# One proportional interleaving list in place of four hand-written ones, in a two-layer language-model tower

## The chip, the cores and the metric

The kernel runs on one core of a Trainium2 chip. The number that counts is the device time of one execution, in microseconds. Below, PE is the matrix engine (PEld its weight loads), DVE the vector engine, ACT the scalar engine with its function tables, POOL the general engine, SP the engine that issues most DMAs.

## The reference

The input is 16 sequences of 256 token numbers. Everything is 256 wide. Two layers follow each other, each an attention-like part and a part of experts:

```python
h = W_E[x] * 16
h = h + L0_attn(layernorm(h))    # RWKV time mix (a scan over time) and channel mix
h = h + L0_ffn(layernorm(h))     # 8 dense experts: gelu(x W1[e] + b1[e]) W2[e], weighted by a top-2 softmax
h = h + L1_attn(layernorm(h))    # RWKV wkv with running maximum: k = x Wk', v = r = x Wr'
h = h + L1_ffn(layernorm(h))
```

The scan of L1_attn keeps two sums and a running maximum per channel:

```python
q = max(pp, u + k);  y = (exp(pp-q) a + exp(u+k-q) v) / (exp(pp-q) b + exp(u+k-q))
pp' = max(pp + w, k);  a, b = exp(pp+w-pp') a + exp(k-pp') v,  exp(pp+w-pp') b + exp(k-pp')
out = (sigmoid(r) * y) @ Wo'
```

L1_ffn begins with a causal attention of 16 heads of width 16 (queries and keys normalised per head), adds it, and then computes four experts of different make: `e0` (up, gelu, down), `e1` (a product of two ups, one of them through silu, then down), `e2` (three layers with gelu and a down), `e3` (down, gelu, up, gelu, out), weighted by a normalised top-2 softmax.

## The kernel before

The 4096 tokens are 8 tiles of 512 (two sequences each). A first function does the embedding and the layer-0 attention of all tiles, some 400 us. Then `phase_bc` does the 8 dense experts of layer 0 (the "dense" part of a tile), the layer-1 attention and causal attention (its "front") and the four layer-1 experts. All products take their operands as sums of a high and a low half in bf16, in three products (high by high, high by low, low by high).

The work of `phase_bc` runs in ten orders, 0 to 9, one behind the other. In order i PE does the dense part of tile i, the front of tile i-1 and the experts of tile i-2 (order 2, and 3 to 6, which the text calls the steady orders); order 1 has no experts, order 7 leaves its experts out, order 8 has the front of the last tile with the experts of two tiles and no dense part, order 9 has only experts. Within an order two kinds of work are braided into one list of tokens:

- Units, the fill. `U` and `D` (text: u:5, d:5) are the up and down products of one 128-wide slice of a dense expert; `I`, `O` and `G` are slices of the layer-1 experts (text: e2_l1.2 is the third slice of that layer; O are the downs, G the gated expert). An up unit is six matmuls of 128x512 into one of two accumulators; ACT reads it with gelu (line 1679) and copies the high half (line 1681), DVE subtracts to get the low half (line 2069), and the down unit needs both halves. The order of the units among themselves is fixed by a plan.
- Front tokens, a long chain with little in it that can run beside itself. `f0`, `f1` are the normalised input's transposes; `f1x` splits them on ACT (lines 1526 and 1527; POOL line 1487 makes the low halves); `f2` is key and receptance on PE; `f2x` evacuates them on ACT (lines 1557 to 1561). The recurrence runs on DVE: A0 and A1 (running maxima, line 1808), Ra, Rb, Rc (sums, a reciprocal at line 1851), with exponentials Rx on ACT (line 1568) and the gates Zx, Z; `f5` is the output product (PE line 2186) and `f5d`, `g5`, `f6`, `f6x` the norm and transposes behind it. Q0 to Q3 are queries, keys and values, Qx their evacuations, X the inverse roots (ACT line 1598, a table of its own), K their use on DVE, T and Tx the transposes (PE line 2258), m0 to m5 maxima of scores, j and N their negatives. Then come eight groups of heads: Sa and Sb the two halves of the scores (PE line 2299), E their exponentials (ACT line 1625), Wa and Wb weights on DVE, V the values (PE lines 2324 to 2327). O is the output, f13, g13, b0, y0, b1, b1x the norm in front of the experts, r1 their logits. r2x and r2 are the gates (softmax, top 2) of the tile before.

Every engine walks the same list of tokens from left to right (`go` and `run`, lines 1298 to 1315) and does its own part of each token; semaphores do the rest. So the place of a token sets the place of its instructions in the queue of each engine: an ACT instruction of `f2x` stands behind the gelu of each unit that is ahead of `f2x` in the list.

The lists of orders 1 to 8 come from four written tables, ORDER_1 (order 1), ORDER_STEADY (2 to 6), ORDER_7 and ORDER_LAST (8). In a table a name is a front token, and `+n` stands for the next n units of the plan; `Plan.braid` (line 1039) expands it. Order 0 and order 9 do not use a table. In order 1, the tokens C0 to C13 split pieces of expert weights on DVE.

ACT needs a table for its functions: gelu, the exponentials and the roots are in different ones, and each change shows as an ACT_TABLE_LOAD in the trace.

Of the kernel before, what the change touches and what calls it, by code (L numbers as in the profile page):

```python
# [13 lines left out]
BATCH, SEQ, D = 16, 256, 256  # L14
# [22 lines left out]
E0, H0 = 8, 1024  # L37
# [94 lines left out]
def phase_a(nc, c):  # L132
# [765 lines left out]
ORDER_1 = (  # L898
# [5 lines left out]
    "V5 +1 Wb6 Sa7 E7 +2 Sb7 Wa7 V6 +1 Wb7 C13 +1 V7 O1 +2 f13 f13x +3 g13 +2 b0 y0 +4 b1 +3 b1x r1").split()  # L904

ORDER_STEADY = (
# [5 lines left out]
    "E7 +2 Sb7 Wa7 V6 +2 Wb7 +5 V7 O1 +3 f13 f13x +5 g13 b0 +6 y0 b1 +1 b1x +2 r1").split()  # L912

ORDER_7 = (
# [5 lines left out]
    "Wb7 +1 V7 +1 O1 +2 f13 f13x +2 g13 b0 +5 y0 +1 b1 +1 b1x +2 r1").split()  # L920

ORDER_LAST = (
# [5 lines left out]
    "+3 b1 b1x +3 r1").split()  # L928

# [1701 lines left out]
```

## Time and profile before

Three executions took 2783.86 to 2784.35 us, median 2784.08. The profiled execution took 2783.86 us; its span is 2782.1 us.

| view of the profile | value |
| --- | --- |
| PE, PEld busy | 2649.8 us (95%), 1822.9 us (66%) |
| DVE, ACT, POOL busy | 1914.4 us (69%), 1849.0 us (66%), 367.0 us (13%) |
| mean granted clock of the core | 0.99 of full speed |
| order 1 on PE | 580.0 to 814.2 us |
| orders 2 to 6 | five of about 289.9 us each, order 3 from 1104.2 to 1394.1 us |
| order 7, order 8 | 2263.9 to 2494.5, 2494.5 to 2708.5 us |
| chain that ended last | PE 70%, ACT 7%, DVE 5%, issue 3% |

How to read it: the page gives busy times and shares over the whole span; a windows view gives them for one stretch, so that a stretch's length less PE's busy time is PE's idle time there. In a timeline a row is one instruction or several alike, with the idle time ahead of it in brackets and the instruction that ended it. A row with x6 holds six instructions, and since matmuls overlap, the distance from start to start is their cost, not the sum of their lengths.

### The profile page before, as it was taken

The numbers are of one execution on the slowest core, as the hardware profiler recorded it, in microseconds if no ns is written. First come the engines' busy times: TensorE is split into PE (matmuls) and PEld (weight loads), VectorE is DVE, ScalarE is ACT, GpSimd is POOL, SyncE is SP. The second block draws the span as 40 slices with busy tenths as digits, with TensorE's granted clock in tenths as the row PEclk, the third lists the DMA queues.
The fourth block names the chain that finished last, engine by engine and source line by source line (L and its number), as shares of the span: only waits on it lengthen the run. The fifth ranks groups of instructions, "written<-read, shape, count | busy, mean of one in ns | idle before, by whom it ended". The sixth has DMA issues, their size and how long they took to land.

```text
span 2782.1 us, 54669 instructions
## 1 busy us (share of the span) xinstructions
PE 2649.8 (95%) x21702; PEld 1822.9 (66%) x22016; DVE 1914.4 (69%) x4037; ACT 1849.0 (66%) x2877; POOL 367.0 (13%) x408
## 2 busy tenths in 40 slices
PE   3999979999999999999999999999999999999998
PEld 1666646666776677667766776677667766774665
DVE  5888855678767565766576657666666668668774
ACT  3777756656776676767676766676667666776744
POOL 4766530001010001000000001000100010011010
PEclk8999989999999999999999999999999999999999
DMA  2010135533342213221222222222222122211012
GB/s 70 24 32 27 51 120 209 182 135 133 116 148 76 84 67 105 76 93 66 98 91 86 77 81 90 93 69 81 97 88 82 66 84 84 77 62 31 28 34 78
DMA packets 59612, 235.86 MB, mean 85 GB/s; under 512 B 6696, under 2 KB 25184, under 8 KB 40800
## 3 DMA queue, kind: packets, MB, share of 16 engines
q1 hardware_dynamic: 57824, 228.14, 23.6%
q0 software_dynamic: 1536, 4.20, 0.5%
q8 instruction: 177, 2.90, 0.4%
q14 instruction: 75, 0.61, 0.1%
HBM read 200.57 MB, written 31.72 MB: 83 GB/s over the span
## 4 chain that ended last, share of the span: by engine, by line
PE 70%; ACT 7%; DVE 5%; issue 3%; POOL 1%; DMA 1%; DVEq 0%; SPq 0%; ACTq 0%
PE c_down L2432 20%; PE up L2417 19%; PE up L2164 12%; PE c_down L2489 4%; PE c_front L2173 2%; ACT L1679 2%; ACT g L1679 2%; PE c_front L2299 1%; PE c_front L2303 1%; PE c_front L2186 1%; ACT c_room L1568 1%; PE c_front L2276 1%; PE c_front L2258 1%; PE c_front L2164 1%; PE c_front L2301 1%
## 5 line engine op out<-in xcount | busy, mean ns | idle before, releaser
L2069 DVE TENSOR_TENSOR c_lo<-g,c_hi 128x512 bf16<-128x512 f32 x720 | 488.3, 695 | 263.8 <-ACT c_hi L1681 252.3
L1679 ACT ACTIVATE g<-up,b 128x512 f32<-128x512 f32 x508 | 347.8, 685 | 408.0 <-PE up L2417 390.5
L1681 ACT ACTIVATE c_hi<-g 128x512 bf16<-128x512 f32 x688 | 433.3, 630 | 24.6 <-PEq L139 2.7
L2432 PE MATMUL c_down<-ring,c_hi 128*128 128x256 bf16 x2048 | 352.5, 275 | 11.5 <-DVE c_lo L2069 6.6
L2417 PE MATMUL up<-xT,c_ring 128*128 128x512 bf16 x1437 | 349.7, 380 | 7.3 <-ACT g L1679 1.9
L2417 PE MATMUL up<-xT,ring 128*128 128x512 bf16 x1416 | 343.9, 380 | 9.2 <-ACT g L1679 4.0
L2432 PE MATMUL c_down<-c_ring,c_hi 128*128 128x256 bf16 x2048 | 347.3, 273 | 0.1
L2432 PE MATMUL c_down<-ring,c_lo 128*128 128x256 bf16 x1024 | 281.2, 275 | 0.0
L2432 PE MATMUL c_down<-c_ring,c_lo 128*128 128x256 bf16 x1024 | 279.1, 273 | 0.0
L2432 PEld LDWEIGHTS c_down<-ring,c_hi 128*128 128x128 bf16 x2048 | 198.6, 98 | 73.3 <-issue 10.3
L2417 PEld LDWEIGHTS up<-xT,c_ring 128*128 128x128 bf16 x1536 | 147.3, 98 | 141.1 <-ACT g L1679 3.7
L1487 POOL TENSOR_TENSOR c_xlo<-room,c_xhi 128x512 bf16<-128x512 f32 x48 | 59.4, 1255 | 1362.7 <-ACT c_xhi L1527 1362.7
L2417 PEld LDWEIGHTS up<-xT,ring 128*128 128x128 bf16 x1506 | 143.7, 98 | 141.3 <-ACT g L1679 5.5
L2432 PEld LDWEIGHTS c_down<-c_ring,c_hi 128*128 128x128 bf16 x2048 | 198.3, 98 | 55.7 <-issue 0.5
L1679 ACT ACTIVATE g<-up 128x512 f32<-128x512 f32 x176 | 104.7, 595 | 121.1 <-PE up L2164 119.6
L2164 PE MATMUL up<-c_hi,c_ring 128*128 128x512 bf16 x584 | 145.8, 380 | 3.9 <-ACT g L1679 1.5
L1625 ACT ACTIVATE c_room<-c_front 128x384 f32<-128x384 f32 x256 | 115.9, 490 | 48.6 <-PE c_front L2303 43.5
L2059 DVE SCALAR_TENSOR_TENSOR h<-c_down,c_gates,h 128x256 f32<-128x256 f32 x256 | 106.0, 477 | 55.3 <-PE c_down L2432 55.2
L1958 DVE CAST room<-c_room 128x384 bf16<-128x384 f32 x256 | 80.2, 355 | 89.5 <-PE c_front L2327 88.0
L1933 DVE TENSOR_REDUCE c_mx<-c_front 128x2 f32<-128x512 f32 (+1 forms) x192 | 118.0, 684 | 33.3 <-PE c_front L2278 31.7
L1961 DVE TENSOR_TENSOR room<-c_room,room 128x384 bf16<-128x384 f32 x256 | 130.8, 553 | 0.0
L2299 PE MATMUL c_front<-room,c_kz 128*128 128x256 bf16 (+1 forms) x512 | 119.4, 246 | 6.9 <-ACT c_room L1625 5.6
(404 smaller groups left out, 5657.3 us busy)
## 6 DMA issues: line engine op xcount, KB each, us to landing
ring<-kept_dense SPq DMA_DIRECT2D x56, 1024.0 KB, 4.8
c_ring<-kept_dense SPq DMA_DIRECT2D x56, 1024.0 KB, 4.8
c_ring<-kept_experts SPq DMA_DIRECT2D x57, 512.0 KB, 3.3
room<-in_WB SPq DMA_DIRECT2D x16, 1024.0 KB, 6.9
c_ring<-kept_experts SPq DMA_DIRECT2D x23, 384.0 KB, 3.4
kept_dense<-ring SPq DMA_DIRECT2D x8, 1024.0 KB, 4.8
kept_dense<-c_ring SPq DMA_DIRECT2D x8, 1024.0 KB, 4.8
c_ring<-in_WC SPq DMA_DIRECT2D x9, 512.0 KB, 4.7
```

Of the source, the lines that this page charges most:

```text
L1625: act.activation(pf[:, n % PB, :], fb[n % 2][:, 0:3 * P], ACT.Exp).then_inc(p_f.sem, 1)
L1679: act.activation(g[:, h % 4, :], ub[n % 2][:, :], ACT.Gelu, bias=bias).then_inc(g_ready.sem, 1)
L1681: act.activation(hi14[:, a, :], g[:, h % 4, :], ACT.Copy).then_inc(hi_ready.sem, 1)
L1933: dve.tensor_reduce(o, fb[n % 4][:, :].rearrange("p (h k) -> p h k", k=w), AX.X, ALU.max).then_inc(mx_ready.sem, 1)
L1961: dve.tensor_tensor(pl[:, n % PB, :], pf[:, n % PB, :], ph[:, n % PB, :], ALU.subtract).then_inc(p_lo.sem, 1)
L2059: dve.scalar_tensor_tensor(c.h[:, at], ob[s // 2][:, (s % 2) * D:(s % 2 + 1) * D - lo], w(s), c.h[:, at], ALU.mult, ALU.add).then_inc(used ...
L2069: dve.tensor_tensor(lo14[:, a, :], g[:, h % 4, :], hi14[:, a, :], ALU.subtract).then_inc(lo_ready.sem, 1)
L2164: m = pe.matmul(bank[:, :], w(wp, k, e * P, P), xs[xp][:, k, :], start=(j == 0 and k == 0), stop=(j == 2 and k == kc - 1))
L2299: pe.matmul(bank[:, lo:lo + w], kz[h % 2][:, h // 2, ks_:ks_ + P], qT[:, h // 2, qs_:SEQ], start=True, stop=False, skip_group_check=True)
L2417: last = pe.matmul(ub[n % 2][:, :], r[:, wp, o + q * P:o + (q + 1) * P], xT[:, xp, q, :], start=(m == 0 and q == 0), stop=(m == 2 and q == ...
L2432: m = pe.matmul(bank, (hi14, lo14)[xp][:, a, s * P:(s + 1) * P], r[:, wp, o + KC * P:o + CHUNK], start=(k == 0 and n == 0 and s % 2 == 0), ...
L2489: m = pe.matmul(ob[s // 2][:, (s % 2) * D:(s % 2) * D + DZ], (hi14, lo14)[xp][:, a, s * P:(s + 1) * P], E(plan, wp, name, k, 0, DZ), start ...
```

## The change

The four tables go. One list, ORDER_F, gives the front tokens with weights between them (`+2.6`, `+5`), written out partly by three small functions. `braid` now spreads the units of a plan by cost: a unit is put at the place where the sum of the weights so far, as a share of all weights, reaches the share of the units' cost that is already placed, counted to the middle of the unit. The costs are written in `cost`: 1.3 for U and D, 2.6 for G, 1.0 for O, 0.65 for each 128 rows that an I unit contracts over. The same list serves plans B (orders 1 and 7), BC (2 to 6) and CC (8), so that the weights stretch or shrink with the work that there is. Two places are then set separately: the C tokens of order 1 stand behind d:2, d:6, d:10 and so on, and Rb0 in the steady orders right behind d:7. No instruction on PE, DVE or POOL is added or removed; the units keep their order, and front tokens keep theirs but for r2x and r2, which stand between f0 and f1 as before.

The diff, of the removed tables only the head of one:

```diff
-ORDER_STEADY = (
-    "+1 f0 +3 r2x r2 +2 f1 +2 f1x +9 f2 f2x A0 +1 Rx0 +2 Ra0 +5 Rb0 +2 Rc0 +4 Zx0 +5 A1 +1 Z0 +1 Rx1 +1 Ra1 +1 Rb1 +7 "
...
+def heads_order(b):
+
+    tokens = []
+    for q in range(HEADS // GROUP):
+        n = b * (HEADS // GROUP) + q
+        tokens += ["Sa%d" % n, "E%d" % n, "+2.6", "Sb%d" % n, "Wa%d" % n, "+2.6"]
+        if q:
+            tokens.append("V%d" % (n - 1))
+        tokens += ["Wb%d" % n, "+3"]
+    if b == 0:
+        tokens[-1:-1] = ["K2"]
+    return " ".join(tokens + ["+2", "V%d" % (b * (HEADS // GROUP) + HEADS // GROUP - 1)])
+
+
+def maxima_order(b):
+    return " ".join("m%d +1.5" % (b * 3 + q) for q in range(3))
+
+
+def keys_order(b):
+    if b == 0:
+        return ("Q0 Q1 +2 Qx0 Qx1 +3.5 Q2 Q3 +1.5 Qx2 Qx3 +5 X +1.3 K0 +5 T0 Tx0 K1 +4 T1 Tx1 +4.5")
+    return "T2 Tx2 K3 +4 T3 Tx3 +5"
+
+
+ORDER_F = " ".join((
+    "f0 +5 r2x r2 +8 f1 +2.5 f1x +3 f2 +3 f2x A0 +8 Rx0 +3 Ra0 +3.5 Rb0 +6 Rc0 +6 Zx0 A1 +7 Z0 Rx1 +3 Ra1 +3.5 Rb1 +6 Rc1 +5 Zx1 Z1",
+    "+2 f5 +3 f5d +6 g5 +4 f6 +2 f6x +3.5", keys_order(0), maxima_order(0), "j0 +2 N0 +1 Nx0 +1.5", heads_order(0),
+    "+1.5 O0 +1", keys_order(1), maxima_order(1), "j1 +2 N1 +1 Nx1 +1.5", heads_order(1),
+    "+1.5 O1 +3 f13 +2 f13x +3 g13 +2 b0 +6 y0 +1 b1 +2 b1x +4 r1 +1.5")).split()
...
+def cost(unit):
+    if unit[0] == "I":
+        return 0.65 * UPS[unit[1]][1]
+    return {"U": 1.3, "D": 1.3, "G": 2.6, "O": 1.0}[unit[0]]
...
     def braid(self, order):
 
-        tokens, n = [], 0
+        total = sum(float(o) for o in order if o[0] == "+")
+        work = sum(cost(u) for u in self.units)
+        tokens, n, given, seen = [], 0, 0.0, 0.0
         for o in order:
-            if o[0] == "+":
-                tokens += self.units[n:n + int(o)]
-                n += int(o)
-            else:
+            if o[0] != "+":
                 tokens.append(o)
+                continue
+            seen += float(o)
+            while n < len(self.units) and given + cost(self.units[n]) / 2 < work * seen / total:
+                given += cost(self.units[n])
+                tokens.append(self.units[n])
+                n += 1
         return tokens + self.units[n:]
...
-        ORDER_B1, ORDER_B = PLAN_B.braid(ORDER_1), PLAN_B.braid(ORDER_7)
-        ORDER_BC, ORDER_CC = PLAN_BC.braid(ORDER_STEADY), PLAN_CC.braid(ORDER_LAST)
+        ORDER_B, ORDER_BC, ORDER_CC = (plan.braid(ORDER_F) for plan in (PLAN_B, PLAN_BC, PLAN_CC))
+
+        ORDER_B1 = list(ORDER_B)
+        for n in range(len(C_PIECES)):
+            ORDER_B1.insert(ORDER_B1.index(("D", 4 * n + 2)) + 1, "C%d" % n)
+
+        ORDER_BC.remove("Rb0")
+        ORDER_BC.insert(ORDER_BC.index(("D", HC0 - 1)) + 1, "Rb0")
```

Three places in the queue of ACT in order 3. In the text of the kernel after, the lines have moved by 15: 1526, 1557, 1598, 1625, 1679 and 1681 are 1541, 1572, 1613, 1640, 1694 and 1696.

The first is the evacuation of key and receptance. L1526 and L1527 are f1x, L1557 to L1561 are f2x, and `g<-up,b` with `c_hi<-g` is one up unit of the dense experts. Before, the units u:1 to u:3 and then f2x:

```order
L1679 ACTIVATE g<-up,b 128x512
L1681 ACTIVATE c_hi<-g 128x512
L1679 ACTIVATE g<-up,b 128x512
L1681 ACTIVATE c_hi<-g 128x512
L1679 ACTIVATE g<-up,b 128x512
L1681 ACTIVATE c_hi<-g 128x512
L1557 ACTIVATE room<-c_front 128x512
L1559 ACTIVATE room<-c_front 128x512
L1561 ACTIVATE room<-c_front 128x512
L1557 ACTIVATE room<-c_front 128x512
```

The kernel after, from f1x on:

```order
L1541 ACTIVATE room<-c_front 128x512
L1542 ACTIVATE c_xhi<-c_front 128x512
L1541 ACTIVATE room<-c_front 128x512
L1542 ACTIVATE c_xhi<-c_front 128x512
L1694 ACTIVATE g<-up,b 128x512
L1696 ACTIVATE c_hi<-g 128x512
L1694 ACTIVATE g<-up,b 128x512
L1696 ACTIVATE c_hi<-g 128x512
L1694 ACTIVATE g<-up,b 128x512
L1696 ACTIVATE c_hi<-g 128x512
L1572 ACTIVATE room<-c_front 128x512
L1574 ACTIVATE room<-c_front 128x512
```

Before, the last unit ahead of f2x is u:3, and d:0 and all of f2 stand behind u:3 on PE; now u:2 and u:3 stand behind f2 on PE and ahead of f2x on ACT.

The second is the roots X (L1598, now L1613), between the last evacuation of queries, keys and values (L1592, now L1607) and the next units. Before:

```order
L1592 ACTIVATE c_vh<-c_front 128x16x16
L1598 ACT_TABLE_LOAD
L1598 ACTIVATE c_inv<-c_inv 128x128
L1679 ACT_TABLE_LOAD
L1679 ACTIVATE g<-up 128x512
L1681 ACTIVATE c_hi<-g 128x512
L1679 ACTIVATE g<-up,b 128x512
```

After:

```order
L1607 ACTIVATE c_vh<-c_front 128x16x16
L1694 ACTIVATE g<-up 128x512
L1696 ACTIVATE c_hi<-g 128x512
L1613 ACT_TABLE_LOAD
L1613 ACTIVATE c_inv<-c_inv 128x128
L1694 ACT_TABLE_LOAD
L1694 ACTIVATE g<-up,b 128x512
L1696 ACTIVATE c_hi<-g 128x512
L1694 ACTIVATE g<-up,b 128x512
```

The unit e2_l3.3 (`g<-up` without a bias) stood behind the roots and stands ahead of them.

The third is the second group of heads, E1 (L1625, now L1640). Before:

```order
L1679 ACTIVATE g<-up,b 128x512
L1681 ACTIVATE c_hi<-g 128x512
L1679 ACTIVATE g<-up 128x512
L1681 ACTIVATE c_hi<-g 128x512
L1625 ACT_TABLE_LOAD
L1625 ACTIVATE c_room<-c_front 128x384 x4
L1679 ACT_TABLE_LOAD
L1679 ACTIVATE g<-up,b 128x512
```

After:

```order
L1694 ACTIVATE g<-up,b 128x512
L1696 ACTIVATE c_hi<-g 128x512
L1694 ACTIVATE g<-up,b 128x512
L1696 ACTIVATE c_hi<-g 128x512
L1640 ACT_TABLE_LOAD
L1640 ACTIVATE c_room<-c_front 128x384 x4
L1694 ACT_TABLE_LOAD
L1694 ACTIVATE g<-up 128x512
L1696 ACTIVATE c_hi<-g 128x512
```

Before, the unit e3_up.0 (`g<-up`) lies between Sa1 and E1, with two downs and u:36 behind it and ahead of Sb1; now E1 follows the units u:35 directly, and e3_up.0 is the one unit between Sa1 and Sb1.

## Rows read from the trace of the kernel before

**Rows 1.** The page's part 1: engine, busy us, share of the span, instructions.

```profile
PE 2649.8 (95%) x21702; PEld 1822.9 (66%) x22016; DVE 1914.4 (69%) x4037; ACT 1849.0 (66%) x2877; POOL 367.0 (13%) x408
```

**Rows 2.** Windows, orders 1, 3, 7, 8: us, busy by engine, PEclk, DMA, GB/s.

```profile
580.00:814.20 234.20, 225.50 (x1990) 160.98 (x2020) 185.54 (x373) 163.16 (x245) 18.61 (x19) 0.99 0.39 133
...
1104.20:1394.10 289.90, 286.40 (x2406) 199.13 (x2440) 190.71 (x415) 196.77 (x300) 16.12 (x19) 1.00 0.25 85
...
2263.90:2494.50 230.60, 223.16 (x1995) 160.57 (x2022) 164.99 (x365) 163.22 (x246) 16.91 (x19) 1.00 0.21 74
2494.50:2708.50 214.00, 193.82 (x1694) 128.09 (x1711) 165.62 (x371) 132.42 (x214) 16.41 (x19) 0.97 0.10 30
```

**Rows 3.** Two of the costliest groups: count | busy, mean ns | idle.

```profile
L2069 DVE TENSOR_TENSOR c_lo<-g,c_hi 128x512 bf16<-128x512 f32 x720 | 488.3, 695 | 263.8 <-ACT c_hi L1681 252.3
...
L1487 POOL TENSOR_TENSOR c_xlo<-room,c_xhi 128x512 bf16<-128x512 f32 x48 | 59.4, 1255 | 1362.7 <-ACT c_xhi L1527 1362.7
```

**Rows 4.** Timeline of PE in order 3: start, us, what, [idle before <-releaser].

```profile
1114.45 0.81 PE L2164 MATMUL up<-c_yhi,c_ring 128*128 128x512 bf16 x3 [0.31 <-ACT g L1679]
...
1126.28 1.03 PE L2164 MATMUL c_front<-c_xhi,c_WF 128*128 128x512 bf16 x4
...
1181.73 1.47 PE L2186 MATMUL c_front<-c_WF,c_xhi 128*128 128x256 bf16 x12
...
1284.81 0.28 PE L2299 MATMUL c_front<-room,c_kz 128*128 128x256 bf16 x1 [0.51 <-ACT c_room L1625]
...
1285.71 0.17 PE L2324 MATMUL c_front<-c_vh,room 128*128 128x17 bf16 x1
...
1286.61 0.38 PE L2432 MATMUL c_down<-ring,c_hi 128*128 128x256 bf16 x2
```

**Rows 5.** Timeline of ACT, a head's exponentials and the roots.

```profile
1282.97 1.28 ACT L1625 ACT_TABLE_LOAD   x1
1284.27 0.87 ACT L1625 ACTIVATE c_room<-c_front 128x384 f32<-128x384 f32 x2
...
2356.99 0.31 ACT L1598 ACTIVATE c_inv<-c_inv 128x128 f32<-128x128 f32 x1
```

**Rows 6.** Timeline of DVE in orders 3, 7 and 8, around the recurrence.

```profile
1129.70 1.27 DVE L1808 TENSOR_TENSOR_SCAN c_pp<-dec,room 128x256 f32<-128x256 f32 x2 [3.75 <-ACT room L1559]
...
1180.46 0.69 DVE L1863 TENSOR_TENSOR c_xlo<-c_room,c_xhi 128x512 bf16<-128x512 f32 x1
...
2286.34 0.69 DVE L1825 TENSOR_TENSOR c_room<-c_room,room 128x512 f32<-128x512 f32 x1 [1.68 <-ACT c_room L1568]
...
2510.57 1.27 DVE L1808 TENSOR_TENSOR_SCAN c_pp<-dec,room 128x256 f32<-128x256 f32 x2 [1.47 <-ACT room L1559]
```

**Rows 7.** Timeline of PE, both ends of the recurrence, first T0.

```profile
2279.79 0.38 PE L2432 MATMUL c_down<-ring,c_hi 128*128 128x256 bf16 x2
...
2329.34 1.91 PE L2186 MATMUL c_front<-c_WF,c_xhi 128*128 128x256 bf16 x16
...
2331.96 1.46 PE L2417 MATMUL up<-xT,ring 128*128 128x512 bf16 x6
2333.26 0.38 PE L2432 MATMUL c_down<-ring,c_hi 128*128 128x256 bf16 x2
...
2360.65 0.61 PE L2258 MATMUL c_front<-identb,c_qs 128*128 128x128 bf16 x8
...
2551.05 1.15 PE L2186 MATMUL c_front<-c_WF,c_xhi 128*128 128x256 bf16 x9
```

**Rows 8.** Timeline of PE, two longer waits in orders 1 and 8.

```profile
657.53 0.66 PE L2195 MATMUL c_front<-ident,c_xn 128*128 128x128 f32 x4 [2.10 <-DVE c_xn L1717]
...
2581.62 0.50 PE L2258 MATMUL c_front<-identb,c_qs 128*128 128x128 bf16 x3 [3.58 <-DVE c_qs L1918]
```

**Rows 9.** Windows right behind those two waits (columns as Rows 2).

```profile
657.60:661.00 3.40, 3.40 (x17) 1.93 (x18) 3.37 (x8) 2.63 (x5) 1.43 (x1) 0.70 0.02 10
2581.60:2588.40 6.80, 6.78 (x54) 6.57 (x55) 4.53 (x12) 3.69 (x5) 0.00 (x0) 0.57 0.01 2
```

More of the change, by code:

```diff
@@ L895 @@
 BIAS = ((0, 0), (0, 1), (1, 0), (0, 2), (2, 0), (1, 1))
-ORDER_1 = (
[5 rows of a table removed]
-    "V5 +1 Wb6 Sa7 E7 +2 Sb7 Wa7 V6 +1 Wb7 C13 +1 V7 O1 +2 f13 f13x +3 g13 +2 b0 y0 +4 b1 +3 b1x r1").split()
-ORDER_STEADY = (
[5 rows of a table removed]
-    "E7 +2 Sb7 Wa7 V6 +2 Wb7 +5 V7 O1 +3 f13 f13x +5 g13 b0 +6 y0 b1 +1 b1x +2 r1").split()
-ORDER_7 = (
[5 rows of a table removed]
-    "Wb7 +1 V7 +1 O1 +2 f13 f13x +2 g13 b0 +5 y0 +1 b1 +1 b1x +2 r1").split()
-ORDER_LAST = (
[5 rows of a table removed]
-    "+3 b1 b1x +3 r1").split()
+def heads_order(b):
[20 more added lines that the diff above has]
+    "+1.5 O1 +3 f13 +2 f13x +3 g13 +2 b0 +6 y0 +1 b1 +2 b1x +4 r1 +1.5")).split()
 UPS = {"e2_l1": (None, KC, HC), "e0_up": (None, KC, HC), "e2_l2": ("e2_l1", HC, HC),
```

19 rows, old and new, of tables (ORDER_1, ORDER_7, ORDER_LAST, ORDER_STEADY) are left out of this document.

## The prediction

> **What bounds the kernel now.** I read first the shares of busy time, then the windows by order, then PE's waits in the timeline. PE is busy for 95% of the span [rows 1]. In a steady order it is busy 286.4 of 289.9 us at full clock, while DVE has 190.7 and ACT 196.8 [rows 2]: PE sets the time there, and the others only matter where one of their results comes later than PE wants it. Up and down units start 1.30 us apart [rows 7], which is the unit of cover below. PE's idle time is 8.7 us in order 1 (234.2 less 225.5), 3.5 in each of orders 2 to 6, 7.4 in order 7 and 20.2 in order 8 [rows 2]: together 53.8. No product is removed, so that is about all that any order could give back, and each new wait of PE is a loss. The named waits (without the hiccups of 0.05) come to 7.4 in order 1, 1.5 in a steady order and 5.9 in order 7.
>
> **The change part by part.** Nothing is added or removed on PE, DVE and POOL, the units keep their order and with them the weight loads on SP's queue, which follow the units' use. ACT's table changes stay as many but for one. What changes is how much fill lies between a front token that PE hands out and the token at which PE needs the answer, and which gelus stand ahead of the front's work on ACT. I go through the steady order, place by place; a wait is what the chain needs less the units that lie over it. An up unit on ACT costs about 1.3, a 128x512 copy 0.6.
>
> - e2_l1.2: before, f1 lay ahead of it and PE still waited 0.31 for a gelu [rows 4]. f1 (about 1.0) goes behind e2_l1.3: 1.3.
> - f2: f1x now stands behind the gelu of u:0 and has two downs of experts and two ups as cover, 4.6. The unit and its gelu take 3.6, f1x's four copies 2.4: the last high half is there at 6.0, the last low half 1.25 later by POOL [rows 3]. Between 1.4 and 2.7; low halves are read last, I take 1.85.
> - The recurrence. Before, A0 began 3.4 us after f2 (1129.70 less 1126.28) [rows 4, 6]. Now it needs f2 whole (5.2), u:2 and u:3 on PE (2.6), the last gelu (1.3) and two copies (1.2): 10.3, so 6.9 later. The cover to f5 grows by three units, 3.9. Before, the last low half was ready at 1181.15, and f5 began at 1181.73 [rows 4, 6]: 0.6 spare. 6.9 less 3.9 less 0.6, with a few low halves queued on DVE: 2.5.
> - Q0 0.5 and Q2 0.6: their evacuations each follow one more unit on ACT.
> - X follows e2_l3.3 on ACT instead of going ahead, and after it come u:26 and the layer e3_down: 2.3 at e3_down, 0.8 at the accumulators behind it.
> - Heads. Sb3 waited 0.51 with V1 ahead of Sa3 as extra cover [rows 4]; V takes 0.9 (1285.71 to 1286.61) and now stands earlier: 1.4. Sb1 gets the same pattern, one unit ahead and one between: 1.4. What sets it is the table load of 1.28 and the first exponentials behind it [rows 5].
> - T3 0.5, m4 1.3 (0 to 2), g13 0.6, f13x and r1 behind one more unit 0.6. These four I could bound only by one unit, 1.3, from above.
>
> The sum is 15.7; the named waits of before, 1.5, are in it or gone: 14.2 more. Five orders: 71.
>
> The Trainium skill, "ScalarE: Activation LUTs" (What ACT_TABLE_LOAD costs), says that a switch costs the load of 1283 ns and a drain of some 1380 ns, 2.66 us in all. Here the exponentials start at 1284.27, right behind a load of 1.28 that began at 1282.97 [rows 5], so no drain shows and I count the load alone. By the page's sum each of the two heads' waits would be 1.4 more, 14 us over five orders.
>
> **Order 7.** The units between f2 and f5 fall from 37 to 29, from 48.1 to 37.7 us. Ra0 began at 2286.34, 6.5 us after f2's end (d:1 started at 2279.79), and f5 43.0 us later [rows 6, 7]. Now the exponentials of Rx0 stand behind u:8, so Ra0 starts about 8.9 after f2; on DVE four low halves of 0.695 [rows 3] leave the stretch and 0.9 of waiting: 8.9 + 43.0 - 3.7 = 48.2, less 37.7, is 10.5 at f5. With all of DVE's idle time there gone it would be 5.0. I take 9, near the upper end, since the chain itself is not shortened. T0: the roots began at 2356.99 and T0 followed at 2360.65 without a spare moment [rows 5, 7]; now the gelus of u:27 and u:28 are ahead of the roots and the cover is seven units as before: 2.9. Single cover at three heads: 4.2. The start (1.4), f2 (1.9), Q2 (1.8) and m, N0, b1 (2.3) are sized as above. Together 23.5, less 5.9: 18.
>
> **Order 1** has the same list with C pieces on DVE, 14 in all. DVE is busy 20.6 more there than in order 7 [rows 2], so about 1.5 each. Three lie in the recurrence (f5: 12), and T1 and N0 get 1.4 and 2.1. 29 less 7.4: 22.
>
> **Order 8.** A0 to f5 took 40.5 (2510.57 to 2551.05) [rows 6, 7], and the cover falls from 12.5 units of experts (32.4) to 11 of 2.59 (28.5): f5 comes 11.6 late in place of some 7. The other waits, sized as above: 2.2 at e2_l1.0 of the second tile, 1.5 at f2, 3.0 at Q2, 2.6 at e0_up.3, 2.8 at T0 (3.58 before), 2.4 at T3, 4 at m and N, 1.3 at Sb1, 0.8 at f13, 3.6 at b1. 35.8 in all, against 20.2 idle and 2.5 of slow work: 13.
>
> **The clock.** After PE had waited 2.10 us the granted clock was 0.70 for 3.4 us, after 3.58 it was 0.57 for 6.8 us [rows 8, 9], between the full level of 2.4 GHz and the half of 1.2: 1.0 and 2.9 us of slow matmuls. I count about eight more such waits, at 1.7 each: 13 (0 to 30).
>
> Sum: 71 + 18 + 22 + 13 + 13 = 137. On the profiled execution of 2783.86 (span 2782.1 and 1.8 around it; 0.2 under the median of the runs) that is 2921; I say 2920.
>
> **The rivals.**
> - The engines catch up. ACT and DVE have 93 and 99 us idle in a steady order [rows 2]; after one late result the next ones may come on time, and then only the recurrence and the single-cover heads cost: 2.5 + 2.8 + 1.85, less 1.5, five times, is 28; orders 7 and 1 at 12 and 15, order 8 at 5: 2845. For it: one long wait hands slack to all that follows. Against it: the waits lie 10 us or more apart, and the slack is again queued behind units.
> - The waits and the clock feed each other. If each wait at f2, f5, e3_down and the heads brings half clock for some 5 us, a steady order pays four times 2 more, 40 over five, and the three others 8 to 10 each: about 2990. For it: rows 9. Against it: most waits of a steady order come out shorter than the two of those rows.
> - Better placed fill. The new list spreads fill evenly over a chain that in orders 7 and 8 waits in places now: if the weights fit these, T0's 3.58 and f6's 2.10 go [rows 8] and with the slow matmuls behind them (2.9 and 1.0) and the smaller waits some 14 us, while the steady orders lose nothing: 2770. The point from which it decides: f5's chain after f2 must be under 37.7 us in order 7, where it took 49.6. The even list also takes queueing away behind Q and heads. Against it: rows 6 and 7.
> - PE isn't the bound. Then new waits fall into time that isn't lost, 2784. The page "Perfetto Trace Analysis" of the Trainium skill (Identifying the Most-Contended Engine) calls matmul busy time a bad measure for TensorE and asks for the share of weight loads instead; that is 66% here [rows 1]. But six matmuls of a unit and the next unit follow each other without a gap at full clock [rows 2, 7], so a wait moves all behind it.
>
> **How the numbers follow.** The sum as above 0.68, engines catching up 0.18, feeding each other 0.08, better fill 0.04, not the bound 0.02. The sum's own range is the unknown prices: the f5 terms (-4 to +2 in orders 7 and 1), the last four steady terms (-15 to +12 over five orders), T0 and Q, the clock (-13 to +17): 2870 to 2970. To the cases beside it the range goes to 2840 and 2990. What a measurement here can tell from no change is 0.2%, 5.6 us: faster 0.03, the same 0.03, slower 0.94.
>
> **What would show it.** A steady order of about 304 us on PE instead of 289.9, with waits before f2 and f5, before the first e3_down and before Sb1 and Sb3 of 1 to 3 us each; f5 in orders 7 and 1 with a wait near 9 and 12; PE's busy time nearly as before but for slow stretches. It is wrong if steady orders stay under 295 us, or if PE waits mainly for DMA, or if the loss sits in orders 1, 7 and 8 alone.

## The result, and the profile after

The changed kernel takes 2950.81 us, median of four runs (2948.53 to 2953.45); the kernel before took 2783.97 beside it. The ratio is 1.06, 95% interval 1.0582 to 1.0618: 167 us slower. The forecast was 2920 with a range of 2840 to 2990, that is 136 us slower.

The page after, the shares of busy time [rows 1] and the chain that ended last:

```profile
PE 2713.9 (92%) x22016; PEld 1817.1 (62%) x22016; DVE 1909.4 (65%) x4037; ACT 1841.3 (62%) x2879; POOL 368.1 (12%) x408
...
PE 52%; DVE 16%; ACT 11%; issue 4%; POOL 2%; DMA 1%; ACTq 0%; DVEq 0%; SPq 0%
```

PE is busy for 92% of a longer span. The chain that ended last was 70% PE, 7% ACT and 5% DVE; now DVE has 16% and ACT 11% of it. More of the time goes by way of the other engines.

Windows over orders 1, 3, 7 and 8 (length, busy time of PE, PEld, DVE, ACT, POOL, then PE's granted clock, share and rate of the DMAs), to be laid beside [rows 2]:

```profile
578.80:839.40 260.60, 234.26 (x2020) 161.61 (x2021) 184.31 (x376) 162.47 (x245) 17.68 (x19) 0.97 0.34 120
...
1147.20:1454.90 307.70, 292.80 (x2443) 197.71 (x2441) 190.70 (x415) 195.11 (x300) 16.77 (x19) 1.00 0.23 80
...
2379.40:2636.70 257.30, 232.93 (x2022) 161.55 (x2020) 162.93 (x365) 165.02 (x248) 16.60 (x19) 0.98 0.19 66
2636.70:2876.60 239.90, 202.13 (x1710) 126.44 (x1709) 164.07 (x367) 133.21 (x215) 15.43 (x19) 0.96 0.08 27
```

| order | before | after | more | forecast, without its clock term |
| --- | --- | --- | --- | --- |
| 1 | 234.2 | 260.6 | 26.4 | 22 |
| 2 to 6, together | 1449.7 | 1540.0 | 90.3 | 71 |
| 7 | 230.6 | 257.3 | 26.7 | 18 |
| 8 | 214.0 | 239.9 | 25.9 | 13 |

DVE and ACT are busy as long as before in each order, within 3 us: nothing was added, PE waits. What it waits for in order 3, engine and line of the waiting instruction, what ended the wait, us in total, times, longest:

```profile
PE up L2179 <- ACT g L1694: 3.2, 3, 2.5
PE c_front L2314 <- ACT c_room L1640: 2.0, 2, 1.1
PE up L2432 <- ACT g L1694: 1.3, 1, 1.3
PE up L2432 <- DVE g L2063: 1.2, 1, 1.2
PE c_front L2179 <- ACT c_xhi L1542: 1.1, 1, 1.1
PE c_down L2504 <- DMA c_ring<-kept_experts: 0.8, 1, 0.8
...
PE c_front L2201 <- ACT c_xhi L1594: 0.7, 1, 0.7
```

The same view of order 3 before had three lines in all:

```profile
PE up L2417 <- ACT g L1679: 0.7, 2, 0.5
PE c_front L2299 <- ACT c_room L1625: 0.5, 1, 0.5
PE up L2164 <- ACT g L1679: 0.3, 1, 0.3
```

Of the lines after, the first is mostly e3_down (2.5), the second Sb1 and Sb3, the third u:15, the fourth a unit behind a gated one, the fifth f2, the sixth the first down of e0, the last f5. All but the fourth and the sixth are places of the forecast.

A second reading is needed, since PE's idle time grew by less than the order: in order 3 it is 14.9 (length less busy time) where 3.5 stood before, 11.4 more, and the order is 17.8 longer. The rest is in PE's busy time, 292.80 for 286.40 at a granted clock of 1.00 with the same products. Part of it is only in the record: the window before holds 2406 PE rows, the one after 2443, and an experiment below that runs the old steady order shows it with 2445 rows as 288.65 busy. Against that row the idle time rose by 13.6 and the busy time by 4.2. The 4.2 are a real cost. The last unit ahead of the wait at e3_down, and the wait:

```profile
1273.27 1.46 PE L2432 MATMUL up<-xT,c_ring 128*128 128x512 bf16 x6
1277.25 1.02 PE L2179 MATMUL up<-c_yhi,c_ring 128*128 128x512 bf16 x4 [2.53 <-ACT g L1694]
```

Units that follow each other start 1.30 apart [rows 7]; ahead of a wait the unit stands with its full 1.46 and the bracket begins only then. PE lost 2.53 and another 0.16. Order 3 has twenty brackets where four stood, so an estimate of this cost is sixteen times 0.16, 2.6 of the 4.2 us that no bracket shows; the rest is not traced. The Trainium skill, "Perfetto Trace Analysis" (Identifying the Most-Contended Engine), says that matmul busy time is not a good measure of how close a kernel is to its limit, because pipelined matmuls look smaller in a trace than they are. Here it misleads as well, though the other way: 4.2 us more of busy time in an order hold no further product.

### The profile page after: what moved, and what is told of

Its sections match the earlier page's. It is cut to its first block, busy times and chain, and to the rows that moved or that the text cites. A ratio compares the mean times of both kernels' runs of the same rounds, so it can differ in the third digit from the quotient of the medians.

```text
span 2950.4 us, 54985 instructions
## 1 busy us (share of the span) xinstructions
PE 2713.9 (92%) x22016; PEld 1817.1 (62%) x22016; DVE 1909.4 (65%) x4037; ACT 1841.3 (62%) x2879; POOL 368.1 (12%) x408
## 4 chain that ended last, share of the span: by engine, by line
PE 52%; DVE 16%; ACT 11%; issue 4%; POOL 2%; DMA 1%; ACTq 0%; DVEq 0%; SPq 0%
PE up L2432 16%; PE c_down L2447 15%; PE up L2179 8%; ACT g L1694 3%; PE c_down L2504 2%; DVE c_lo L2084 2%; PE c_front L2201 1%; PE c_front L2188 1%; DVE c_mx L1948 1%; PE c_front L2314 1%; DVE c_room L1866 1%; PE c_front L2179 1%; PE c_front L2318 1%; POOL c_xlo L1502 1%; DVE h L2074 1%
## 5 line engine op out<-in xcount | busy, mean ns | idle before, releaser
L1696 ACT ACTIVATE c_hi<-g 128x512 bf16<-128x512 f32 x688 | 433.1, 630 | 24.4 <-PEq L139 2.7
L2432 PE MATMUL up<-xT,c_ring 128*128 128x512 bf16 x1536 | 370.3, 379 | 7.1 <-ACT g L1694 6.9
L2432 PE MATMUL up<-xT,ring 128*128 128x512 bf16 x1506 | 366.2, 381 | 6.7 <-DVE g L2063 6.0
L2447 PE MATMUL c_down<-ring,c_hi 128*128 128x256 bf16 x2048 | 352.5, 274 | 14.9 <-DVE c_lo L2084 6.7
L2179 PE MATMUL up<-c_hi,c_ring 128*128 128x512 bf16 x624 | 154.7, 386 | 9.1 <-ACT g L1694 5.3
L1640 ACT ACTIVATE c_room<-c_front 128x384 f32<-128x384 f32 x256 | 115.8, 489 | 66.4 <-PE c_front L2318 63.5
L2179 PE MATMUL up<-c_yhi,c_ring 128*128 128x512 bf16 x448 | 116.5, 383 | 22.1 <-ACT g L1694 19.3
```

What stands on the lines that cost most here:

```text
L1640: act.activation(pf[:, n % PB, :], fb[n % 2][:, 0:3 * P], ACT.Exp).then_inc(p_f.sem, 1)
L1696: act.activation(hi14[:, a, :], g[:, h % 4, :], ACT.Copy).then_inc(hi_ready.sem, 1)
L2179: m = pe.matmul(bank[:, :], w(wp, k, e * P, P), xs[xp][:, k, :], start=(j == 0 and k == 0), stop=(j == 2 and k == kc - 1))
L2432: last = pe.matmul(ub[n % 2][:, :], r[:, wp, o + q * P:o + (q + 1) * P], xT[:, xp, q, :], start=(m == 0 and q == 0), stop=(m == 2 and q == ...
L2447: m = pe.matmul(bank, (hi14, lo14)[xp][:, a, s * P:(s + 1) * P], r[:, wp, o + KC * P:o + CHUNK], start=(k == 0 and n == 0 and s % 2 == 0), ...
```

## The experiments

The orders' lengths below are from the start of an order's first PE instruction to that of the next order.

**One list in one kind of order.** The edit, in the changed kernel:

```diff
-        ORDER_B, ORDER_BC, ORDER_CC = (plan.braid(ORDER_F) for plan in (PLAN_B, PLAN_BC, PLAN_CC))
+        ORDER_BC = PLAN_BC.braid(ORDER_F)
+        ORDER_B1, ORDER_B = PLAN_B.braid_counts(ORDER_1), PLAN_B.braid_counts(ORDER_7)
+        ORDER_CC = PLAN_CC.braid_counts(ORDER_LAST)
```

> The new list in orders 2 to 6 alone; orders 1, 7 and 8 go by their old tables. Theory (each wait belongs to a place of its own order and nothing is carried over): the five steady orders come to 307.8 us each as in the changed kernel, 18 more than before, orders 1, 7 and 8 stay within 1 us of before, in all +90: 2874 us. Rival (late results are handed from order to order, and feed each other): the steady orders cost clearly less or more than 90 in sum when their neighbours are the old ones, or orders 7 and 8 become more than 5 us longer than before.

Measured: 2871.91 us, ratio 1.032 (1.0303 to 1.0337). Windows of orders 1, 3, 7 and 8:

```profile
580.30:814.40 234.10, 225.55 (x2020) 160.38 (x2020) 185.47 (x373) 162.94 (x245) 18.61 (x19) 1.00 0.38 133
...
1122.20:1430.90 308.70, 294.11 (x2443) 198.81 (x2441) 190.92 (x415) 195.35 (x300) 16.76 (x19) 0.99 0.23 80
...
2355.70:2585.80 230.10, 224.69 (x2023) 160.74 (x2021) 165.85 (x362) 163.28 (x246) 16.96 (x19) 1.00 0.21 74
2585.80:2798.30 212.50, 193.55 (x1714) 127.18 (x1711) 165.56 (x370) 132.42 (x214) 16.41 (x19) 0.98 0.09 30
```

The five steady orders take 1541.3 us together for the 1540.0 of the changed kernel, and their neighbours are within 1.5 us of before. The loss is local: order by order it adds up, and places can be mended and read one by one.

**The old steady list for all orders.** The edit: the list's weights are taken from ORDER_STEADY, as the cost of the units that stood in each gap. The steady orders go by that table itself, and Rb0 has no separate place.

```diff
+        for o in ORDER_STEADY:
+            if o[0] == "+":
+                steady.append("+%r" % sum(cost(u) for u in PLAN_BC.units[n:n + int(o)]))
...
+        ORDER_B, ORDER_CC = (plan.braid(steady) for plan in (PLAN_B, PLAN_CC))
+        ORDER_BC = PLAN_BC.braid_counts(ORDER_STEADY)
```

> Again one list, spread by cost as in the change, but its weights are those of the old steady table (the cost of the units that stood in each gap). Orders 2 to 6 are then as before, 289.9 us each. Theory (it is the weights, the gaps of the new list, that are wrong): orders 1, 7 and 8 lose little, under 8 us each: about 2800 us. Rival (it is the use of one list for plans that differ in their fill): orders 1, 7 and 8 lose about what they lose in the changed kernel, 26 us each: about 2863 us.

Measured: 2884.32 us, ratio 1.0366 (1.0349 to 1.0383).

```profile
581.00:847.20 266.20, 236.09 (x2019) 164.23 (x2020) 185.38 (x374) 162.82 (x245) 17.56 (x19) 0.96 0.34 117
...
1137.20:1427.10 289.90, 288.65 (x2445) 199.19 (x2442) 190.74 (x415) 196.77 (x300) 16.12 (x19) 1.00 0.24 85
...
2296.90:2560.60 263.70, 236.51 (x2026) 164.89 (x2024) 163.91 (x365) 165.72 (x248) 16.44 (x19) 0.96 0.18 65
2560.60:2809.80 249.20, 206.18 (x1713) 128.51 (x1711) 165.36 (x369) 133.40 (x215) 15.80 (x19) 0.94 0.08 26
```

The rival holds, and more: with weights that cost nothing in the steady orders, orders 1, 7 and 8 lose 32, 33 and 35, more than with the new list. In orders 7 and 8 nothing but the one list differs from the kernel before (in order 1 the C tokens too), so the loss there is that of a list stretched over plans with less fill, with either of the two sets of weights; that no set could fit all of them is not shown. In the steady orders it is the weights, since the old ones cost nothing there.

**The roots first.** The edit, behind the braid:

```diff
+        put_before(ORDER_BC, "X", ("I", "e2_l3", 3, 0))
```

> The changed kernel, with the roots X moved ahead of the unit e2_l3.3 in the steady orders; nothing else. Theory (the place of X in the queue of ACT makes the gelu of u:26 late, and with it e3_down): the waits of 2.53 at e3_down.0 and 0.58 at the accumulators go, with some 0.17 for each that stands as busy time ahead of a wait: 3.4 us per steady order, 17 in all, 2934 us. Rival (the chain behind X sets the time and the wait only moves, to T0, T1 or a later gelu): under 1 us per order, about 2950 us.

Measured: 2965.33 us, ratio 1.0661 (1.0643 to 1.0679); the steady orders came to 309.8 to 311.2. The wait stands one unit earlier, at u:27:

```profile
1279.58 1.34 PE L2438 MATMUL up<-xT,c_ring 128*128 128x512 bf16 x4 [2.50 <-ACT g L1700]
```

Both theories fail, mine most: it got worse by 14 us. ACT's queue in the changed kernel shows why:

```profile
1266.96 0.69 ACT L1694 ACTIVATE g<-up,b 128x512 f32<-128x512 f32 x1 [2.36 <-PE up L2432]
...
1268.22 0.58 ACT L1602 ACTIVATE room<-c_front 128x512 f32<-128x512 f32 x1
...
1270.70 0.60 ACT L1602 ACTIVATE room<-c_front 128x512 f32<-128x512 f32 x1 [0.86 <-DVE c_inv L1906]
...
1273.50 1.28 ACT L1613 ACT_TABLE_LOAD   x1
1274.80 0.31 ACT L1613 ACTIVATE c_inv<-c_inv 128x128 f32<-128x128 f32 x1
...
1276.42 0.69 ACT L1694 ACTIVATE g<-up,b 128x512 f32<-128x512 f32 x1
```

The first row is the gelu of u:25, and Qx2 (1268.22) and Qx3 (1270.70) come behind it. The roots need Qx3's sums from DVE, so they are late on either side of e2_l3.3 as long as Qx3 stands there, and the gelu behind them, of u:26 in the changed kernel and of e2_l3.3 here, holds the accumulator that a later unit wants.

That explains why nothing was won, not why 14 us were lost. Those show behind the wait. It is 2.50 in each of the five orders, but in three of them the unit behind it took 1.70 to 2.74 us in place of 1.47, and in the other two the accumulators made PE wait 2.61 (0.58 in the changed kernel). In order 3 the granted clock fell behind this wait, where it was 1.00 behind the 2.53 of the changed kernel:

```profile
1279.60:1284.00 4.40, 4.40 (x12) 1.46 (x12) 3.68 (x11) 3.11 (x5) 0.00 (x0) 0.61 0.38 158
```

**The evacuation first.**

```diff
+        put_before(ORDER_BC, "f2x", "f2", 1)
+        put_before(ORDER_BC, "A0", "f2x", 1)
```

> The changed kernel, with f2x and A0 moved to stand directly behind f2 in the steady orders, ahead of u:2, u:3 and d:0. Theory (the recurrence starts late because its evacuation stands behind two gelus on ACT): A0 starts 4 to 5 us earlier in the order, the waits of 1.28 at u:15 and 0.65 at f5 go, with the drain ahead of each 2.3 us per steady order, 11 in all: 2940 us. Rival (DVE's work in the stretch sets f5, or the delayed gelus of u:2 and u:3 make d:0 and u:4 wait in their place): under 1 us per order, about 2950 us.

Measured: 2953.20 us, ratio 1.0611 (1.0593 to 1.0629): no change. The steps A0 (L1823, here L1830) and Rb0 on DVE in order 3, of the changed kernel, which starts that order at 1147.16:

```profile
1178.44 1.27 DVE L1823 TENSOR_TENSOR_SCAN c_pp<-dec,room 128x256 f32<-128x256 f32 x2 [1.57 <-ACT room L1574]
...
1197.04 0.68 DVE L1855 TENSOR_TENSOR c_room<-c_room,c_av 128x512 f32<-128x512 f32 x1
```

And of this one, which starts it at 1148.89:

```profile
1173.28 1.27 DVE L1830 TENSOR_TENSOR_SCAN c_pp<-dec,room 128x256 f32<-128x256 f32 x2 [4.75 <-ACT room L1581]
...
1198.78 0.68 DVE L1862 TENSOR_TENSOR c_room<-c_room,c_av 128x512 f32<-128x512 f32 x1
```

A0 is 6.9 us earlier in its order (24.4 for 31.3), more than the 4 to 5 of the theory, and Rb0 is where it was, 49.9 in both; the waits of 1.28 at u:15 and 0.65 at f5 stayed. Rb0 stands behind d:7 in the list, and DVE has the additions of d:7 to do first, which PE finishes at its own pace. So the delay that I counted was real and not on the path; the line of the change that puts Rb0 behind d:7 pins the recurrence. f5's 0.65 is for Zx1, which stands on ACT behind the gelu of u:18. The next run but one moves Rb0 and Zx1; there f5's wait goes and u:15's falls to 0.25.

**Qx2 and Qx3 first.**

```diff
+        put_before(ORDER_BC, "Qx2", "Q3", 1)
+        put_before(ORDER_BC, "Qx3", "Qx2", 1)
```

> The changed kernel with one move in the steady orders: Qx2 and Qx3 stand directly behind Q3, ahead of u:25 (the roots X stay behind e2_l3.3, where the change has them). Theory (the 2.5 at e3_down come from the gelu of u:25 ahead of Qx2 on ACT, which makes the roots late wherever they stand): the waits at e3_down.0 and at the accumulators behind it go, 3.4 us per steady order with the drains, 17 in all: 2934 us. Rival (the roots' own place behind e2_l3.3 is enough to keep the wait): at least half of it stays, 2942 us or more.

Measured: 2944.26 us, ratio 1.0577 (1.0561 to 1.0594); steady orders of 306.4. Half of the wait stays:

```profile
1276.88 0.81 PE L2186 MATMUL up<-c_yhi,c_ring 128*128 128x512 bf16 x3 [1.38 <-ACT g L1701]
```

The rival holds: the roots' place alone keeps 1.38 at e3_down, and the 0.58 at the accumulators is untouched.

**Six places at once.**

```diff
+        put_before(ORDER_BC, "Qx2", "Q3", 1)
+        put_before(ORDER_BC, "Qx3", "Qx2", 1)
+        put_before(ORDER_BC, "Rb0", ("U", 9))
+        put_before(ORDER_BC, "Zx1", ("U", 18))
+        put_before(ORDER_BC, "Sb1", ("U", 36), 1)
...
+        put_before(ORDER_BC, "Sb3", ("D", 37), 1)
...
+        put_before(ORDER_BC, "f1", ("O", "e0_down", 0, 0))
+        put_before(ORDER_BC, "f1x", ("U", 0))
```

> The changed kernel with six places of the steady orders mended: Qx2 and Qx3 directly behind Q3; Rb0 where the weights put it, ahead of u:9; Zx1 ahead of u:18; one more unit between Sa and Sb of the heads 1 and 3; f1 ahead of the first down of e0; f1x ahead of u:0. Theory (each wait has a place and a cause of its own, and PE pays the wait and some 0.17 more for the drain ahead of it): e3_down and accumulators 3.4, u:15 1.4, f5 0.8, Sb1 and Sb3 2.4, f2 1.1, the start of e2_l1 1.0, in sum 10.1 of the 18 us per steady order: 297.6 us each, 2901 us in all. Rival (the chain is short of fill as a whole, so that a wait that is taken away comes back at the next place): less than half of it, 2925 us or more.

Measured: 2910.50 us, ratio 1.0459 (1.0443 to 1.0475).

```profile
1140.90:1440.50 299.60, 289.25 (x2401) 197.97 (x2440) 190.93 (x416) 195.12 (x300) 16.77 (x19) 1.00 0.24 83
```

299.6 us, 8.1 less than 307.7. No bracket is left at f2, f5, Sb1 or Sb3, and u:15 has 0.25, as before the change. The brackets that went sum to 7.1, at seven places, and 0.4 came back, at e2_l1 (0.49 for 0.22) and T3 (0.72 for 0.58): 6.7 in all, and with 0.16 for each place it is 7.8. What is missing against the forecast is the part at e3_down that the run before explains.

**Gated units and the roots.** On top of the six:

```diff
+        put_before(ORDER_BC, "X", ("I", "e2_l3", 3, 0))
+        put_before(ORDER_BC, "E7", ("G", 3, 0), 1)
+        put_before(ORDER_CC, "E7", ("G", 1, 1), 1)
```

> The kernel with the six places mended, and three more moves: in the steady orders the roots X ahead of e2_l3.3 (Qx2 and Qx3 already stand directly behind Q3) and E7 behind the gated unit g:3.0; in order 8 E7 behind g:1.1 of the second tile. Theory (both the evacuations Qx2, Qx3 and the roots have to stand ahead of their units for the roots to be early; a gated unit between Sa and Sb waits for ACT, whose exponentials E7 wait for Sb): e3_down and accumulators lose 2.3 and u:55 1.3 per steady order, 296.0 us each; order 8 loses 1.6 at g:1.1 and 3 to 4 at g:2.1, some 235 us; in all 2888 us. Rival (moving the roots up delays a gelu as it did alone, and the gated units' waits are of the chain and move on): 2905 us or more.

Measured: 2913.72 us, ratio 1.0465 (1.0448 to 1.0483): 3.2 more than with the six places alone, steady orders of 300.8 for 299.6, past the rival's 2905. The 1.43 at u:55 is gone, so that part of the theory holds: with E7 ahead of the gated unit on ACT, as the change has it, the next unit waits; with E7 behind it, it doesn't. (The gated unit lies between Sa7 and Sb7 in both.) The keys' wait has moved again, to the first down of e2_l4, and its releaser is now DVE:

```profile
1267.29 0.33 PE L2522 MATMUL c_down<-c_ring,c_hi 128*128 128x192 bf16 x2 [2.60 <-DVE h L2092]
```

The accumulators are freed by the additions of d:23, which stand on DVE behind K0, and K0 behind the low half of u:26. Order 8 stayed at 240.3, so the second move is not shown to help: the wait of 2.56 at g:2.1 went, that of 1.69 at g:1.1 stayed, 0.94 came at g:3.1, and the granted clock of the order was 0.95 for 0.96. That order is not steady to a microsecond: with its list unchanged it came to 239.9 to 243.2 in these runs.

**The whole cluster.**

```diff
+        put_before(ORDER_BC, "K0", ("U", 26))
...
+        for order in (ORDER_B, ORDER_B1):
+            put_before(order, "Qx2", "Q3", 1)
+            put_before(order, "Qx3", "Qx2", 1)
+            put_before(order, "X", ("U", 28))
+            put_before(order, "K0", ("U", 29))
```

> The kernel with the six places mended and E7 behind g:3.0, and now the whole cluster at the keys mended: in the steady orders Qx2 and Qx3 directly behind Q3, X ahead of e2_l3.3 and K0 ahead of u:26 (as the old steady table has them); in orders 1 and 7 Qx2 and Qx3 behind Q3, X ahead of u:28, K0 ahead of u:29. Theory (evacuations and roots on ACT and K0 on DVE each have to stand ahead of their unit; one that is left behind keeps the whole wait, which only changes the token it shows at): in the steady orders no wait is left at e3_down or at the accumulators, with the slow matmuls behind it 4.1 less than with X alone, 296.7 us each; in orders 1 and 7 T0's 3.4 and the slow matmuls behind it go, 4 to 5 us each; in all 2887 us. Rival (the cover from Q3 to the accumulators is itself too short for this chain): 299 us or more per steady order, 2905 us in all.

Measured: 2891.09 us, ratio 1.0387 (1.037 to 1.0404).

```profile
1134.60:1431.30 296.70, 289.60 (x2402) 198.01 (x2441) 190.74 (x416) 195.12 (x300) 16.79 (x19) 1.00 0.24 83
```

296.7 us, and no wait at u:27, e3_down or the accumulators. Three queue places had to be right together; with one or two left behind, half of the wait or all of it stayed, at another token or the same. In order 7, T0's wait is gone and the order is 251.6 us, 5.7 shorter than in the changed kernel (3.9 to 4.3 shorter than in the three runs before, which leave its list alone); in order 1 only 2.6 came, since T1 then waits 2.13 for K1 behind the piece C6 on DVE. Of what is left against the kernel before, some 108 us, 34 stand in the steady orders and 74 in orders 1, 7 and 8.

**The old head of the list in orders 1 and 7.**

```diff
+            head = plan.braid_counts(old[:old.index("f5") + 1])
...
+            tail = plan.braid(ORDER_F[ORDER_F.index("f5") + 1:])
...
+        ORDER_B, ORDER_B1 = spliced(PLAN_B, ORDER_7), spliced(PLAN_B, ORDER_1)
```

> The changed kernel, but in orders 1 and 7 the part of the list from f0 to f5 is that of the old tables (37 units between f2 and f5 in place of 29); the units that are left are spread over the rest of the new list by its weights. Theory (the recurrence waits because it gets too little fill, and the rest of the order has some to spare): the waits and slow matmuls around d:12, d:13, d:16 and f5, 9.5 us in order 7 and 13 in order 1, go, and the rest loses less than 4 each: 2933 us. Rival (fill is scarce in these orders as a whole): the 8 units are missed behind f5, and at least 7 us come back in each: 2945 us or more.

Measured: 2942.52 us, ratio 1.057 (1.0554 to 1.0587). Between the two:

```profile
581.30:832.40 251.10, 230.81 (x1991) 162.75 (x2021) 185.12 (x378) 163.23 (x245) 18.84 (x19) 0.98 0.35 124
...
2373.50:2626.70 253.20, 229.61 (x1991) 161.67 (x2020) 164.97 (x365) 164.29 (x247) 16.70 (x19) 0.98 0.19 67
```

And T0 in order 7, in PE's timeline:

```profile
2480.87 1.03 PE L2311 MATMUL c_front<-identb,c_qs 128*128 128x128 bf16 x8 [4.72 <-DVE c_qs L1971]
```

The waits of the recurrence are gone in both orders; order 1 is 9.5 shorter, order 7 only 4.1, since there other waits came or grew behind f5: T0 4.72 for 3.41, and N0 1.57, Q0 1.15 and f13 1.90, where nearly nothing stood. So fill is scarce in order 7 as a whole; its old table had no wait over 1.2 with the same units.

**The old tables, mended.** Four moves in the kernel before (the first diff line has C4 and C6, the last Rx0):

```diff
-    ... +2 f5 +1 C4 f5d +1 g5 +3 f6 ... +2 C6 +1 T0 Tx0 K1 +1 T1
+    ... +2 f5 +1 f5d +1 g5 C4 +3 f6 ... +2 +1 T0 Tx0 K1 C6 +1 T1
-    ... Sb1 +2 Wa1 V0 Wb1 +1 Sa2 E2 Sb2
+    ... Sb1 +1 Wa1 V0 Wb1 +1 Sa2 E2 +1 Sb2
-    ... f2 f2x A0 Rx0 +1 Ra0
+    ... f2 f2x A0 +1 Rx0 Ra0
```

> The kernel before with five small moves, by what the experiments say of queues: in order 8 Rx0 behind e2_l1.3 of the second tile, so that this unit's gelu is not behind exponentials that wait for DVE; in order 1 the piece C4 behind g5 and C6 behind K1 on DVE, off the way of f6 and T0; in order 7 one unit from ahead of Wa1 to the cover between Sa2 and Sb2. Theory (queue places decide): order 8 loses 3 to 5 of its slow stretch at e2_l2, order 1 up to 4 at f6 and 1.7 at T1, order 7 1.3: 2774 us (2771 to 2780). Rival (these waits are the chain's own and only move): 2784 us within 2.

Measured: 2785.28 us, ratio 1.0008 (0.9999 to 1.0017): the rival holds. In order 1 the wait at f6 fell from 2.10 to 1.07 and T1's from 1.75 to 0.86. But C5 now waits on DVE for its load, and Qx1 and Q3 behind it; the timeline of DVE and then of PE:

```profile
665.30 0.69 DVE L1745 CAST c_ring<-c_ring 128x1024 bf16<-128x1024 f32 x1 [2.95 <-DMA c_ring<-in_WC]
```

```profile
671.90 0.77 PE L2173 MATMUL c_front<-c_WF,c_xhi 128*128 128x512 bf16 x2 [2.29 <-ACT c_vh L1592]
```

The order is 2.7 longer, the others within 1 us of before. In order 8 the two waits at e2_l2, 2.91 and 1.48, became 1.48 and 3.61. No version that beats the kernel before was found.

## Why the prediction was right, and where it was not

**What bounds it** held: PE's products are the floor, and each new wait of PE is lost time; that the losses add up by order is shown by the kernel with the list in the steady orders alone. The 53.8 us of idle time before are too many: with complete records (the windows of the first two experiments) they are 8.6, 1.2 in each steady order, 5.4 and 19.0, some 39.

**The steady order, place by place.** Forecast and measured bracket: f2 1.85 and 1.45 (1.10 and 0.35); u:15 with f5 2.5 and 1.93; Q0 0.5 and 0.20; Q2 and Q3 0.6 and 0.76; e3_down 2.3 and 2.53; accumulators 0.8 and 0.58; Sb1 1.4 and 1.07; Sb3 1.4 and 0.97; T3 0.5 and 0.58; g13 0.6 and 0.42; r1 0.6 and 0.40; m4 1.3, of which 0.3 showed. With the places not seen, the idle time came out at 14.9 for 15.7. Three steps were wrong in their cause though near in size:

- The start of e2_l1, forecast as 1.3 for a gelu. It is 0.22 for the gelu and 0.82 ahead of it, at the first down of e0, for a DMA of its weights. With f1 moved from behind it, PE comes to that down earlier than the weights.
- The recurrence. "A0 6.9 later" came to 7.4 (it begins 10.85 after f2, 1178.44 less 1167.59, for 3.42 before), and it isn't what makes f5 wait; the pinned Rb0 and the place of Zx1 are. The line of the change on Rb0 stood in the diff and had no term in the sum.
- The cluster at the keys. I put the whole 2.3 on X; it takes Qx2 with Qx3, X and K0 together, and what is left behind of them keeps half of it or more.

Not seen at all: N1 0.38, Sa4 0.40, 0.48 at the gated g:2.0 and 1.20 at u:55 behind the gated g:3.0; together 2.5, which made up for most of the 3.5 by which the forecast places fell short. That the sum came so near is in part luck.

**The term that was mis-sized** is PE's busy time, which was to stay "nearly as before but for slow stretches". Before and after, from windows with complete records (before: orders 1, 7 and 8 of the first experiment, 2 to 6 of the second):

| order | idle, before and after | busy, before and after |
| --- | --- | --- |
| 1 | 8.6, 26.3 | 225.6, 234.3 |
| 2 to 6, together | 6.1, 73.4 | 1443.6, 1466.6 |
| 7 | 5.4, 24.4 | 224.7, 232.9 |
| 8 | 19.0, 37.8 | 193.6, 202.1 |

Idle time rose by 123 us in all; the terms of the forecast without the clock were 124. Busy time rose by 48.5, and the forecast had 13 for it, as the clock: here lies the whole of the 31 us by which the forecast was short. Two parts of the 48.5 can be estimated: the clock at 15 (below), and 0.16 at each of some 110 more waits than before, 17. The other 16 are not traced. I counted a wait as its bracket; it costs more.

**Orders 1 and 7.** T0 3.42 and 3.41 for 2.9, Q2 1.74 for 1.8, the heads 3.5 for 4.2; in order 7, b1 1.60 with nothing at m and N0, for 2.3 in all. The recurrence's wait came in two places, 2.46 ahead of d:13 and 3.23 at f5 in order 7, with smaller ones 7.2 for 9; in order 1 they were 3.92 and 3.24, in all 8.0 for 12. Not forecast: T2 and T3 (0.74 and 1.71 in order 7), where the list has one unit ahead of T2 and the old table three. **Order 8** was the worst estimate, 13 for 26 (with some 3 of it the clock). Its forecast waits came (Q2 2.96 for 3.0, e0_up.3 3.28 for 2.6, T3 2.33 for 2.4, and 5.18 and 3.25 in the recurrence for 11.6), and the gated units, 1.46 and 2.34, were missed. In sum the waits were right, 37.1 for 35.8; what fails is the subtraction of 2.5 for slow work that would go: busy time rose by 8.5 instead.

**The clock.** Forecast 13 in all. The wait at f5 in order 7:

```profile
2449.80 1.46 PE L2201 MATMUL c_front<-c_WF,c_xhi 128*128 128x256 bf16 x6 [3.23 <-ACT c_xhi L1594]
```

Windows right behind the wait of 2.53 at e3_down in orders 3, 4 and 5, and one right behind this one (columns as above):

```profile
1277.30:1282.00 4.70, 4.08 (x42) 2.92 (x43) 4.63 (x12) 3.65 (x6) 0.00 (x0) 1.00 0.08 30
...
1585.00:1589.50 4.50, 4.33 (x26) 2.89 (x27) 4.43 (x12) 2.92 (x5) 0.00 (x0) 0.62 0.06 25
1893.60:1898.10 4.50, 4.50 (x34) 2.80 (x34) 4.43 (x12) 3.09 (x6) 0.00 (x0) 0.68 0.04 18
...
2449.80:2455.00 5.20, 5.20 (x30) 3.64 (x31) 2.99 (x6) 0.00 (x0) 0.00 (x0) 0.71 0.00 0
```

After 3.23 the clock was 0.71 for 5.2 us, between its levels of 2.4 and 1.2 GHz: 1.5 us lost. After the same 2.53 it was full in order 3, and 0.62 and 0.68 in orders 4 and 5: the length of a wait alone does not tell what the clock does behind it. From the clocks of the windows (0.97 for 0.99 in order 1, 0.98 for 1.00 in order 7, 0.96 for 0.97 in order 8) an estimate of the loss is 5.5, 5 and 3; orders 4 and 5, with 0.99 for 1.00, are 308.5 and 308.2 us for 307.7 or 307.8, 1.2 more. That is some 15 in all, near the forecast, and the rival in which waits and clock feed each other (8 us in each steady order) did not come. The rival in which the engines catch up did not either: in the experiment with six places the brackets that were taken away shortened the orders, and only 0.4 of 7.1 came back.

**The table loads.** The prediction set the price of a switch by the trace, 1.28, against 2.66 by the Trainium skill, "ScalarE: Activation LUTs" (What ACT_TABLE_LOAD costs). Sb1 waited 1.07 and Sb3 0.97, under my 1.4 and far under the 2.8 that the page's sum gives, and the roots at 1274.80 start right behind the load of 1273.50: the measurement decides for the load alone.

## What to carry to other kernels

When engines walk one list in order, a token's place is a place in the queue of every engine: look for what is queued ahead of it on the scalar and vector engines, and for the instruction that pins it, before counting its delay. A cluster of steps that feed each other keeps half of its wait or more until the last of them is moved; one move alone can make it worse. Count a wait of the matrix engine as its bracket and the drain ahead of it, and don't scale one interleaving over loops with different amounts of fill.

## What the runs showed that was not expected

An order with the same PE work can show 286.40 or 288.65 us of PE busy time at the same length of 289.90, by 39 matmul records that one trace lacks; where busy time carries an argument, the row counts have to be compared first. And PE's busy time can rise by 4 us in an order (288.65 to 292.80) at full clock without any more work, in part by the tails of matmuls ahead of waits (2.6 of it, by the estimate above).

The same wait of 2.53 us, at the same unit of five equal orders, was followed by full clock in three of them and by 0.62 and 0.68 in two.
